# A two-layer decoder kernel: masks of the second cross-attention behind its first norm, zero products and key weights at the opening, rounding and store of the last groups rearranged

### What is the reference?

```python
# x (2, 1024, 256), ctx (2, 154, 256); each step is added to the residual x
x = x + _L0_attn_ref(_layernorm(x), ...)    # group norm, linear attention with decay, group norm, FFN
x = x + _L0_xattn_ref(_layernorm(x), ctx, ctx, ...)
x = x + _L0_ffn_ref(_layernorm(x), rhs)     # int8 product
x = x + _L1_attn_ref(_layernorm(x), ...)    # gated linear attention
x = x + _L1_xattn_ref(_layernorm(x), ctx, ctx, wq, wk, wv, wo, mask)
x = x + _L1_ffn_ref(_layernorm(x), ...)     # quantised, depthwise convolution, silu, quantised

# inside the second cross-attention
att = jnp.einsum('bhqd,bhkd->bhqk', qh, kh) / np.sqrt(DH)
att = jnp.where(mask[None, None, :, :], att, -jnp.inf)

# inside the last FFN, once per projection
scale = 127.0 / jnp.clip(jnp.max(jnp.abs(x), axis=-1, keepdims=True), 1e-05)
return jnp.clip(jnp.round(x * scale), -128, 127) / scale
```

### Which lines change?

Opening: the key and query weights get a load group and a semaphore of their own, issued ahead of the other tables, and the projections wait for these alone (the wait for the other tables moves to the value projection, K). TensorE runs seven products of zeros (512 columns, f32) before its first transposes and two more behind the first group product. GpSimd's bias add of a block (v) moves from ahead of the previous block's steps to behind the block's own q steps (s, d). Cross-attention 1: GpSimd's mask work waits for the first normalised block. Last FFN: the step r of the last three groups runs on VectorE, and the last block is stored in four pieces of 128 KB.

```diff
+PROJECTIONS = ("kw", "qw")
-SECOND = ("ob", "ob_col", "vw", "qw", "kw", "ow", "parity", "decay", ...
+SECOND = ("ob", "ob_col", "vw", "ow", "parity", "decay", ...
...
-    "POOL": "Y1-- Y2-- Y3-- Y0- v+ s d",
+    "POOL": "Y1-- Y2-- Y3-- Y0- s d v",
...
             load_named(R, A, sp, FIRST, R.s_c)
+            load_named(R, A, sp, PROJECTIONS, R.s_k)
             load_named(R, A, sp, R.second, R.s_r)
...
+            pe.wait_ge(cleared, 1)
+            for _ in range(7):
+                nc.tensor.matmul(ps[:, U, :], vp[0][:, 0:P], vp[1][:, 0:512], start=True, stop=True)
             pe.wait_ge(R.s_i, 16)
...
                     gn1.mix(pe, n, ps[:, 0 if n else KV, :])
+                    if n == 0:
+                        for _ in range(2):
+                            nc.tensor.matmul(ps[:, U, :], vp[0][:, 0:P], vp[1][:, 0:512], start=True, stop=True)
...
                     m0, w, signal = (0, "qw", q_ready) if st == "q" else (2, "kw", k_ready)
-                    pe.wait_ge(R.s_r, R.all_r)
+                    pe.wait_ge(R.s_k, 16 * len(PROJECTIONS))
...
                 elif st == "K":
+                    pe.wait_ge(R.s_r, R.all_r)
...
             if not zero_mask:
+                pool.wait_ge(xn_ready, 1)
                 nc.gpsimd.tensor_copy(mf[:, :], W["mask"][:, :]).then_inc(mask_own, 1)
...
-    "DVE": "l@2+0 d1-3 e0-1 y@1+3 z@3+3 d0-3 m-7 e1-1 v-10",
+    "DVE": "l@2+0 d1-3 e0-1 y@1+3 z@3+3 d0-3 m-7 e1-1 r-8 v-10",
...
+BN_LAST = 3
...
+                if name == "r" and (engine == "DVE") != (j - int(lag) >= BN_TURNS - BN_LAST):
+                    continue
...
+                if i < NB - 1:
+                    sp.wait_ge(x_done, i * SUB + SUB)
+                    sp.dma_start(... the block ...).then_inc(stored, 16)
+                    continue
+                for s in range(SUB):
+                    sp.wait_ge(x_done, i * SUB + s + 1)
+                    sp.dma_start(out[b, t + s * P:t + (s + 1) * P, :], R.x[:, tokens(i, s)]).then_inc(stored, 16)
...
+                elif st == "r":
+                    behind(dve, "n", n)
+                    behind(dve, "Q", n - 2)
+                    nc.vector.tensor_scalar(hq[n % 2][:, :], hh[n % 2][:, :], -MAGIC, None, ALU.add).then_inc(q_ready, 1)
```

More of the change, by code:

```diff
@@ L43 @@
 FIRST = ("group_mean", "gn1")
-SECOND = ("ob", "ob_col", "vw", "qw", "kw", "ow", "parity", "decay", "k_decay", "q_decay", "chunk_decay", "same_head",
+PROJECTIONS = ("kw", "qw")
+SECOND = ("ob", "ob_col", "vw", "ow", "parity", "decay", "k_decay", "q_decay", "chunk_decay", "same_head",
           "b2", "gn2", "w1", "b1", "w2")
@@ L1811, in _ @@
                 b, t = i // (NB // B), i % (NB // B) * BLK
[L1812 to L1815, removed]
+                if i < NB - 1:
+                    sp.wait_ge(x_done, i * SUB + SUB)
+                    sp.dma_start(out[b, t:t + BLK, :].rearrange("(t p) d -> p t d", p=P),
+                                 R.x[:, tokens(i, 0, SUB)].rearrange("p (t d) -> p t d", d=D)).then_inc(stored, 16)
+                    continue
+                for s in range(SUB):
+                    sp.wait_ge(x_done, i * SUB + s + 1)
+                    sp.dma_start(out[b, t + s * P:t + (s + 1) * P, :], R.x[:, tokens(i, s)]).then_inc(stored, 16)
+            sp.wait_ge(stored, (NB - 1 + SUB) * 16)
         @block.gpsimd
@@ L2003, in program @@
         R.s_x = [ctx.enter_context(nc.semaphore(f"x{i}_loaded")) for i in range(NB)]
-        R.s_i, R.s_c, R.s_r, R.s_w, R.s_b = (ctx.enter_context(nc.semaphore(n)) for n in (
-            "ident_loaded", "first_loaded", "layer0_loaded", "weights_loaded", "lent_loaded"))
+        R.s_i, R.s_c, R.s_k, R.s_r, R.s_w, R.s_b = (ctx.enter_context(nc.semaphore(n)) for n in (
+            "ident_loaded", "first_loaded", "projections_loaded", "layer0_loaded", "weights_loaded", "lent_loaded"))
         R.second = [n for n in R.order if n in SECOND]
-        R.third = [n for n in R.order if n not in FIRST + SECOND + LENT and n != "ident"]
+        R.third = [n for n in R.order if n not in FIRST + PROJECTIONS + SECOND + LENT and n != "ident"]
         R.all_r, R.all_w = 16 * len(R.second), 16 * len(R.third)
```

### Where does the old version spend its time?

How to read it: one execution, slowest core, us unless ns; L and a number is a source line. 1 busy time by engine, 2 the same in 40 slices (tenths; PEclk the granted TensorE clock), 3 DMA queues, 4 the chain that set the end, 5 groups by cost and what they waited for, 6 DMA issues and landing times. The chain is left out here.

```text
span 911.1 us, 18869 instructions
## 1 busy us (share of the span) xinstructions
PE 831.1 (91%) x6842; PEld 523.0 (57%) x6842; DVE 662.0 (73%) x2303; ACT 399.8 (44%) x778; POOL 51.2 (6%) x56
## 2 busy tenths in 40 slices
PE   2889998998799999998999999997999998889995
PEld 2556766886353545445467777784535344445664
DVE  6777765345986879779855546557788799779994
ACT  1443442323053534354764333441344354246777
POOL 1331221000000000000100000003000000000000
PEclk8999999999799999998999999998999999889999
DMA  9600002000000000000000000000000000000001
GB/s 325 239 2 3 2 2 94 1 1 1 0 2 2 2 1 1 2 2 1 1 1 1 1 1 1 2 1 1 1 1 2 1 1 1 1 0 1 24 24 47
DMA packets 11947, 18.21 MB, mean 20 GB/s; under 512 B 2640, under 2 KB 8400, under 8 KB 11472
## 3 DMA queue, kind: packets, MB, share of 16 engines
q1 hardware_dynamic: 11856, 17.00, 5.3%
HBM read 14.90 MB, written 2.10 MB: 19 GB/s over the span
## 5 line engine op out<-in xcount | busy, mean ns | idle before, releaser
L1257 ACT ACTIVATE xa_w<-xa_ps 103x1024 f32<-103x1024 f32 (+1 forms) x96 | 92.5, 1021 | 82.9 <-PE xa_ps L1195 63.0
L1164 PE MATMUL xa_ps<-xa_kb,xa_qt 32*128 32x308 f32 x512 | 78.1, 480 | 9.4 <-DVE xa_mx L1020 4.6
L1020 DVE CUSTOM_DVE_ANT_0 xa_junk<-xa_ps,xa_far 128x154 bf16<-128x154 f32 x256 | 63.6, 315 | 17.4 <-PE xa_ps L1164 17.3
L1007 DVE TENSOR_SCALAR xa_pen<-xa_ps 128x616 bf16<-128x616 f32 x64 | 50.9, 795 | 25.3 <-PE xa_ps L1164 25.1
L1020 DVE CUSTOM_DVE_ANT_0 xa_junk<-xa_ps,xa_pen 128x154 bf16<-128x154 f32 x256 | 66.0, 314 | 2.2
L1179 PE MATMUL xa_ps<-xa_qt,xa_kb 32*103 32x512 f32 (+1 forms) x384 | 58.6, 638 | 4.2 <-ACT xa_w L1257 2.7
L1164 PEld LDWEIGHTS xa_ps<-xa_kb,xa_qt 32*128 32x128 f32 x512 | 33.5, 188 | 45.5 <-issue 38.8
L1209 PE MATMUL xa_ps<-xa_w,xa_vb 103*32 103x512 f32 (+1 forms) x384 | 50.5, 596 | 0.4
L1929 PE MATMUL bn_ps<-bn_hs,diag 128*128 128x512 f32 x96 | 47.7, 610 | 3.3 <-DVE bn_hs L1855 3.3
L1209 PE MATMUL xa_ps<-xa_w,w_den_rows 103*32 103x512 f32 (+1 forms) x384 | 50.2, 592 | 0.0
L1020 DVE DVE_READ_ACCUMULATOR2_ANT xa_mx<- 128x1 f32 x512 | 43.0, 84 | 0.0
(11 more groups left out here) (293 smaller groups left out, 1740.1 us busy)
## 6 DMA issues: line engine op xcount, KB each, us to landing
x_res<-in_x SPq DMA_DIRECT2D x4, 512.0 KB, 5.9
w_bw<-in_bw SPq DMA_DIRECT2D x2, 1024.0 KB, 5.9
out_x<-x_res SPq DMA_DIRECT2D x4, 512.0 KB, 3.0
w_w<-in_w SPq DMA_DIRECT2D x2, 512.0 KB, 5.8
w_decay<-in_decay SPq DMA_DIRECT2D x1, 1024.0 KB, 7.8
w_ctx<-in_ctx SPq DMA_DIRECT2D x1, 616.0 KB, 9.1
w_x_wq<-in_x_wq SPq DMA_DIRECT2D x2, 256.0 KB, 7.8
w_x_wk<-in_x_wk SPq DMA_DIRECT2D x2, 256.0 KB, 7.8
```

What stands on the lines that cost most here:

```text
L1007: nc.vector.tensor_scalar(pen[u % 3][:, m * 2 * PAIR:(m + 1) * 2 * PAIR].rearrange("p (g k) -> p g k", g=2), ps[:, at:at + 2, 0:PAIR], 0.0 ...
L1020: ins = nc.vector.tensor_tensor_reduce(junk[:, at * CTX:(at + 1) * CTX], ps[:, bank("M", m, u) + h // 2, off:off + CTX], mask, 1.0, -3e38, ...
L1164: ins = nc.tensor.matmul(ps[:, bank(st, n, u) + g, 0:PAIR], qt[i % 2][r, kk * BLK + s * P:kk * BLK + (s + 1) * P], kb[b][kk][r, :], start= ...
L1257: nc.scalar.activation(w[(u * 3 + n) % 5][0:MT[n], h * 2 * BLK:(h + 1) * 2 * BLK].rearrange("p (g n) -> p g n", g=2), ps[0:MT[n], at:at + ...
```

### What were the times without the change?

| | before |
|---|---|
| time, median of 3 (lowest to highest) | 911.57 us (910.71 to 912.66) |
| profiled execution | 912.9 us, span 911.1 us |
| mean granted TensorE clock | 0.97 |
| busy: PE, DVE, ACT, POOL | 91%, 73%, 44%, 6% |
| store of one block, 512 KB, to landing | 3.0 us (median of 4) |
| 256-column f32 products of the front FFN (L731) | 128 in 29.1 us |

### Faster or slower?

Run time went down by 1.2%.

The changed kernel takes 901.24 us (median of 4, 899.45 to 901.80) against 911.25 us before (median of 4); the ratio is 0.9882, 95% interval 0.9866 to 0.9899. The forecast was 900.4 us, 897.5 to 904.5. The profiled execution took 900.96 us, its span is 899.1 us.

What follows compares the result with a forecast made beforehand. The prediction took serial work at three places, with nothing running beside it, to bound the time: opening 3.5, second cross-attention 5.5 and end 2.2 us sum to 11.2, giving 900.4 us, range 897.5 to 904.5.

Steps and rivals of the forecast that it cites:

- Second cross-attention: Start of cross-attention 1: moving GpSimd's mask work removes TensorE's idle time and keeps its clock up; 5.5 us gained.
- TensorE's idle time and its fallen clock: Start of cross-attention 1: 3.9 us idle before the transposes, 2.0 for value products, 0.8 for transposes at half clock.
- the masks' new place: Cross-attention 1: masks now last to about 625 and can hold the second normalisation; 1.2 us given back.
- Opening: Kernel start: keys first, zeros keeping TensorE busy and the bias add later let what follows start earlier; 3.5 us taken.
- the case that the first transposes run at full clock too: Kernel start: what follows starts 4.1 us earlier, instead of 3.3, if the first transposes also run at full clock.
- early keys and zeros: Kernel start: keys loaded first and zeros keeping TensorE busy, so that keys end near 23.5; no separate size.
- The strongest way to slower: Four later residual adds each stall VectorE 2.35 us, 9.4 lost; mask stall merely moves: 915.3 us; slower given 0.03.
- End: Last FFN's last group and final store: rounding on VectorE and a smaller last store; 2.2 us gained.
- Rounding on VectorE: Last group of the last FFN: rounding takes an estimated 1.1 us there, bringing the last add forward 1.3 us.
- The store in pieces: Kernel end: a last store of 128 instead of 512 KB lands perhaps 0.9 us sooner, at 325 GB/s.
- the sum: Whole kernel: gains at opening, second cross-attention and end add to 11.2 us, giving 900.4 us.
- the three priced places: Opening 3.5 us, second cross-attention 5.5 us and end 2.2 us, where nothing runs beside the serial work.

Runs made afterwards that it cites:

- the idle products: Changed kernel without the mask work's wait, plus eight, then four, 512-column products filling TensorE's gap in cross-attention 1: 905.91 us, then 903.69 us.

### Why was the prediction right, and where its terms were off?

The main cause of the gain (911.25 to 901.24 us) is that GpSimd no longer works beside VectorE's normalisations on which a whole stage waits; close to half of it lies at the start of the second cross-attention. With the mask work put back to the stage's start, and nothing else, the kernel took 904.57 us, 4.4 us more by the ratios, and the distance from the stage's first key product to its first maximum went from 11.89 back to 18.22 us. With the bias add alone put back ahead it took 904.04 us, 4.0 us more.

- *Second cross-attention, forecast 5.5 us: right.* The forecast took 6.7 us for TensorE's idle time and its fallen clock, less 1.2 for the masks' new place. 6.9 were won up to the first scores, 6.3 up to the first maximum, and 5.3 remained by the last FFN. Both parts were shown. That the masks would hold the second normalisation instead was forecast too: it took 5.06 us, but VectorE had time there, and the first maximum came 1.55 instead of 0.95 us behind the first scores: 0.6 lost instead of 1.2.
- *Opening, forecast 3.5 us: right in the net, by luck: too little for the opening itself and nothing for the add's new place cancelled.* The opening itself gained 4.7 us (5.15 less 0.49 for an earlier input), more than the forecast, which had 4.1 only for the case that the first transposes run at full clock too; they did. Then the bias add of block 3, at its new place, ran beside the group variance of the second norm, whose steps went from 0.16 to 1.00 and 0.58 us: 1.25 lost. The gain hangs on the bias add's place: with the add alone put back ahead, the normalisation took 5.43 us, the kernel 904.04 us, 4.0 more by the ratios, and nothing was left of the opening's gain, for this kernel was 0.39 us ahead of the one before, with an input that had landed 0.53 us sooner. So the forecast's other two steps, early keys and zeros, gained nothing together while the add stood in the way. Once it is gone, the zeros are worth about 1.55 us in the opening; without them the kernel took 901.11 us, which can't be told from the change. The key weights' early load was not tried alone: in the changed kernel the keys start at 18.32, while the wait for the other tables ended at 20.02.
- *The strongest way to slower, four adds that each stall VectorE 2.35 us: one of them did, by 1.25.* In the other places VectorE's larger instructions read PSUM, which beside GpSimd costs nothing here: each product read from PSUM took 0.68 us beside an add and without one. The Trainium skill's "SBUF — State Buffer" (Who interferes with whom) says that VectorE's fast SBUF-to-SBUF forms contend with GpSimd, that its instructions with two SBUF inputs contend with a GpSimd instruction that reads SBUF, and that those with at most one SBUF input outside the fast modes do not; the trace agrees for all three (normalisation 1.38 to 5.43, group variance 0.16 to 1.00, statistics 1.39 us beside the masks and without them).
- *End, forecast 2.2 us: right way, mis-sized.* It gained 3.7. Rounding on VectorE was put at 1.1 us, with no row behind the figure, and took 0.67 to 0.69, and the last add came 2.40 us earlier, not 1.3: the forecast followed only the last group, but the gain had begun ahead of it: counted from the scaling of the 13th group, that of the last two groups already came 0.94 and 1.25 us earlier. With the rounding put back on ScalarE the kernel took 903.59 us and those 2.4 us were gone. The store in pieces gave 1.3 us (3.4 to 2.1 us from the last add to the end), where 0.9 was estimated; 384 KB less at the 325 GB/s that the estimate names would have made 1.2.
- *What the sum had no term for: the clock elsewhere.* In stretches that the change does not touch, the granted clock was 0.77 instead of 0.94, 0.69 instead of 0.75, and 0.94 instead of 0.89, which cost 1.35 and 1.1 us and gave back 1.55. They fall differently from kernel to kernel: without the zeros, the first of these stretches cost less and the lead of the changed kernel went from 1.67 to 0.9 us there. The steps as measured add up to 12.0 us between the two traces, but the medians differ by 10.0: the trace before is of an execution of 912.9 us, 1.7 above the median, and the one after of 900.96, 0.3 below. Executions of one kernel differ in their mean granted clock too: 0.979 in one of 899.84 us, 0.971 in one of 904.83 us. In these traces the three priced places gained 12.5 us, the earlier input 0.5, and the clock took 0.9 back; that 11.2 us were forecast and 10.0 measured is therefore in part luck.

### What carries over to other kernels?

Look at a stage's start for GpSimd work beside a short VectorE instruction from SBUF to SBUF on which all else waits: move the GpSimd work behind it, and check what it meets at the new place. The gap of 3.9 us on TensorE cost twice here, once as a gap and once as half clock behind it. Of several steps that shorten the same stretch, those beside the longest wait gain nothing until that wait is gone. Price a step moved between engines by following all of the groups that the move touches, not the last alone.

### What did the runs show of the hardware that was not expected?

- A product of 512 f32 columns appears as two instructions and takes 0.88 us at full clock (eight in 7.03 us, 16 instructions; four in 3.60): half of what I had planned for the idle products fitted the gap.
- VectorE rounds 1024 f32 elements per partition into bf16 in 0.67 us, where ScalarE took 1.05 to 1.13.
- A lead won early in the kernel can be gone 220 us later, because the stretches at half clock fall otherwise: the kernel without the zeros was 1.68 us behind at 68 us and 0.1 at 287 us. From 149 to 287 us it ran the same 726 TensorE instructions as the changed kernel in 137.87 instead of 139.44 us, at a granted clock of 0.93 instead of 0.91.
